# Mixture of experts on one core: GpSimd copies each overflow block's first-layer weights into a buffer at fixed addresses, and the 1/64 scale moves into the output pair

### Which function is being tuned?

```python
logits = silu(x @ rw1 + rb1) @ rw2 + rb2
k_logits, k_index = top_k(logits, 2)
k_prob = softmax(k_logits)
for e in range(8):                     # w1[e]: 256x1024, w2[e]: 1024x256
    we = sum(where(k_index == e, k_prob, 0), axis=-1)
    out = out + we[:, None] * (silu(x @ w1[e] + b1[e]) @ w2[e] + b2[e])
```

### What does the change do?

GpSimd, after its last split, reads how many overflow blocks there are, and for each reads the owner and copies the two float16 parts of that expert's first-layer weights (2 x 128 x 2048) into one of the three stages of the ring, now free. TensorE's hidden matmuls of an overflow block wait for the copy and read from the stage, at addresses fixed in the program; the output matmuls read as before. The factor 1/64 moves from the block weights (`wslot`) to the two operations that form the output pair.

```diff
@@ -211,6 +211,8 @@
 
             at = 2 * (part * DC * HID + start)
             return wp_bytes[:, expert, at:at + 2 * n].rearrange("p e n -> p (e n)").bitcast(F16)
+
+        first_ring = stage[:, :, :].rearrange("p s n -> p (s n)").bitcast(F16).rearrange("p (s l n) -> p s l n", s=STAGE, l=2)
 
         rh = wp[:, E - 1].rearrange("p l n -> p (l n)").rearrange("p (l c n) -> p l c n", l=2, c=HC)
 
@@ -312,7 +314,7 @@
         xg_done = sem("xg_done")
         xg_out = sem("xg_out")
         turn_done = sem("turn_done")
-        wslot_sum = sem("wslot_sum")
+        first_copied = sem("first_copied")
         turn_out = sem("turn_out")
         h_done = sem("h_done")
         h_act = sem("h_act")
@@ -525,6 +527,26 @@
                 if k in LOW_BY_POOL:
                     split(k)
 
+
+            def copy_first(b):
+
+                expert = pool.value_load(owner[0:1, b - E:b - E + 1], min_val=0, max_val=E - 1)
+                if b - E >= STAGE:
+                    pool.wait_ge(h_done, 2 * (b - STAGE + 1))
+                for l in range(2):
+                    pool.tensor_copy(first_ring[:, (b - E) % STAGE, l, :],
+                                     weights(bass.ds(expert, 1), l, 0, DC * HID)).then_inc(first_copied, 1)
+
+            for k in LOW_BY_DVE:
+                wait_low_part(pool, k)
+            for k in LOW_BY_POOL:
+                wait_low_part(pool, k)
+            pool.wait_ge(owner_ready, 1)
+            extras = pool.value_load(owner[0:1, EXTRA:], min_val=0, max_val=EXTRA)
+            for b in range(E, NBLK):
+                with pool.If(extras > b - E):
+                    copy_first(b)
+
         @block.tensor
         def _(pe):
             pe.wait_ge(consts, 2)
@@ -882,6 +904,11 @@
                                   start=(t == 0), stop=(t == NT - 1))
                 m.then_inc(turn_done, 1)
 
+            def first_weights(b, l, start):
+                if b >= E:
+                    return first_ring[:, (b - E) % STAGE, l, start:start + P]
+                return weights(expert(b), l, start, P)
+
             def hidden_chunk(b, hc):
 
                 half, i = divmod(hc, 4)
@@ -889,13 +916,15 @@
                     pe.wait_ge(xg_out, b + 1)
                     wait_high_part(pe, 2 * min(b, E - 1) + 1)
                     wait_low_part(pe, 2 * min(b, E - 1) + 1)
+                    if b >= E:
+                        pe.wait_ge(first_copied, 2 * (b - E + 1))
                 if i == 0 and b:
                     pe.wait_ge(h_lo, 2 * (b - 1) + half + 1)
                 n = 0
                 for dc in range(DC):
                     for wl, xl in ((1, 0), (0, 1), (0, 0)):
                         m = pe.matmul(ps[:, 2 + half, i * P:(i + 1) * P],
-                                      weights(expert(b), wl, dc * HID + hc * P, P), xg[:, b % 2, xl, dc, :],
+                                      first_weights(b, wl, dc * HID + hc * P), xg[:, b % 2, xl, dc, :],
                                       start=(n == 0), stop=(n == 5))
                         n += 1
                 if i == 3:
@@ -1452,9 +1481,7 @@
                 if b >= 4:
                     dve.wait_ge(sum_done, b - 3)
                 dve.tensor_copy(onehotT[:, b % 4, :], ps[:, 6, 0:2 * P].bitcast(F16))
-                dve.tensor_reduce(wslot[:, b:b + 1], ps[:, 6, 2 * P:2 * P + 2], AX.X, ALU.add).then_inc(wslot_sum, 1)
-                dve.wait_ge(wslot_sum, b + 1)
-                dve.tensor_scalar(wslot[:, b:b + 1], wslot[:, b:b + 1], 1 / WSCALE, None, ALU.mult).then_inc(turn_out, 1)
+                dve.tensor_reduce(wslot[:, b:b + 1], ps[:, 6, 2 * P:2 * P + 2], AX.X, ALU.add).then_inc(turn_out, 1)
 
             def hidden(b):
                 for half in range(2):
@@ -1471,9 +1498,10 @@
                 dve.wait_ge(y_act, b + 1)
                 if b >= 2:
                     dve.wait_ge(sum_done, b - 1)
-                dve.tensor_copy(yp[:, b % 2, 0, :], ps[:, 4, 0:D]).then_inc(y_hi, 1)
+                dve.tensor_scalar(yp[:, b % 2, 0, :], ps[:, 4, 0:D], 1 / WSCALE, None, ALU.mult).then_inc(y_hi, 1)
                 dve.wait_ge(y_hi, b + 1)
-                dve.tensor_tensor(yp[:, b % 2, 1, :], ps[:, 4, 0:D], yp[:, b % 2, 0, :], ALU.subtract).then_inc(y_pair, 1)
+                dve.scalar_tensor_tensor(out=yp[:, b % 2, 1, :], in0=ps[:, 4, 0:D], scalar=1 / WSCALE,
+                                         in1=yp[:, b % 2, 0, :], op0=ALU.mult, op1=ALU.subtract).then_inc(y_pair, 1)
 
             def used(b):
                 return dve.If(extras > b - E) if b >= E else nullcontext()
```

### Where does the old version spend its time?

The page is one execution under the profiler, slowest core; times in us unless marked ns, Lnnn a source line. Parts: engine busy times, 40 slices in busy tenths (PEclk is TensorE's granted clock), DMA queues, the critical chain, the costliest instruction groups (busy, mean ns, idle before and its releaser), DMA issues.

```text
span 266.4 us, 7262 instructions
## 1 busy us (share of the span) xinstructions
PE 225.5 (85%) x2889; PEld 187.9 (71%) x2889; DVE 163.8 (61%) x344; ACT 131.5 (49%) x299; POOL 128.4 (48%) x98
## 2 busy tenths in 40 slices
PE   1899999999999399774993689999999998897580
PEld 1657767887787287763583578999999987786450
DVE  2966747776867232487588989858866644624312
ACT  1426866768577015553483286469674433332200
POOL 2796299968599991013010826994996000000000
PEclk9999999999999655995797569999999999999977
DMA  6839504432314224000005041584500000000002
GB/s 218 213 93 358 191 4 159 144 91 88 101 61 158 78 84 157 2 4 1 0 2 160 0 160 33 154 291 160 159 2 4 2 0 2 2 2 2 7 5 81
DMA packets 18168, 22.87 MB, mean 86 GB/s; under 512 B 3449, under 2 KB 15825, under 8 KB 18129
## 3 DMA queue, kind: packets, MB, share of 16 engines
q1 hardware_dynamic: 18130, 22.33, 25.9%
HBM read 21.79 MB, written 0.52 MB: 84 GB/s over the span
## 4 chain that ended last, share of the span: by engine, by line
PE 49%; POOL 20%; DVE 13%; issue 8%; ACT 6%; DMA 1%; PEld 0%; PEldq 0%; DVEq 0%; ACTq 0%; POOLq 0%
PE ps L897 14%; PE ps L914 12%; POOL wp L490 8%; POOL stage L488 4%; PE ps L761 4%; POOL wp L486 4%; PE ps L862 3%; PE ps L940 3%; PE ps L649 2%; PE ps L638 2%; POOL hp L490 2%; DVE we L1487 2%; DMA xs<-in_x_dram 1%; PE ps L684 1%; PE ps L586 1%
## 5 line engine op out<-in xcount | busy, mean ns | idle before, releaser
L490 POOL TENSOR_TENSOR wp<-stage,wp 128x2048 f16<-128x2048 f32 x13 | 54.9, 4222 | 1.1
L897 PE MATMUL ps<-xg,wp 128*128 128x128 f16 x576 | 40.8, 223 | 3.7 <-ACT xg L1144 2.0
L1155 ACT ACTIVATE ps<-ps,biasT 128x128 f32<-128x128 f32 x96 | 26.7, 341 | 29.3 <-PE ps L897 29.3
L897 PEld LDWEIGHTS ps<-xg,wp 128*128 128x128 f16 (+1 forms) x576 | 36.7, 100 | 5.7 <-issue 4.3
L914 PE MATMUL ps<-wp,hp 128*128 128x256 f16 (+1 forms) x288 | 37.8, 281 | 3.2 <-issue 3.0
L488 POOL TENSOR_SCALAR stage<-stage 128x2048 f32<-128x2048 f32 x14 | 27.8, 1983 | 25.2 <-ACT wp L1008 19.8
L1465 DVE CAST hp<-ps 128x512 f16<-128x512 f32 x24 | 16.5, 689 | 26.7 <-ACT ps L1155 26.6
L914 PEld LDWEIGHTS ps<-wp,hp 128*128 128x128 f16 x288 | 27.3, 100 | 7.8 <-issue 4.0
L1022 ACT ACTIVATE prob<-ps,nmax 128x256 f32<-128x256 f32 x64 | 25.1, 477 | 6.7 <-DVE nmax L1253 6.4
L1253 DVE TENSOR_REDUCE nmax<-ps 128x4 f32<-128x1024 f32 x16 | 19.5, 1222 | 11.3 <-PE ps L614 11.2
L667 PE MATMUL ps<-ident,prob 128*128 128x128 f32 x128 | 18.3, 285 | 4.6 <-DVE pT L1286 4.6
(11 more groups left out here) (192 smaller groups left out, 425.6 us busy)
## 6 DMA issues: line engine op xcount, KB each, us to landing
stage<-in_L_ffn_w_dram SPq DMA_DIRECT2D x16, 1024.0 KB, 5.4
ctx_ring<-in_ctx_dram SPq DMA_DIRECT2D x4, 512.0 KB, 5.1
stage<-in_L_ffn_rw_dram SPq DMA_DIRECT2D x1, 1024.0 KB, 7.9
xs<-in_x_dram SPq DMA_DIRECT2D x1, 512.0 KB, 3.8
out_dram<-xn SPq DMA_DIRECT2D x4, 128.0 KB, 1.8
wraw<-in_L_xattn_q_w_dram SPq DMA_DIRECT2D x1, 256.0 KB, 4.1
wraw<-in_L_xattn_k_w_dram SPq DMA_DIRECT2D x1, 256.0 KB, 4.3
wraw<-in_L_xattn_v_w_dram SPq DMA_DIRECT2D x1, 256.0 KB, 4.5
```

What stands on the lines that cost most here:

```text
L490: pool.tensor_tensor(lo, w, hi, ALU.subtract).then_inc(split_lo_p, 1)
L897: m = pe.matmul(ps[:, 2 + half, i * P:(i + 1) * P], weights(expert(b), wl, dc * HID + hc * P, P), xg[:, b % 2, xl, dc, :], start=(n == 0), ...
L1155: m = act.activation(piece, piece, ACT.Silu, bias=bias, scale=1 / WSCALE)
```

### How fast was the old version?

| what | value |
|---|---|
| time, median of 3 (lowest to highest) | 269.14 us (268.12 to 269.16) |
| the profiled execution: its own time / span in the trace | 268.11 us / 266.4 us |
| TensorE matmuls busy / weight loads busy | 225.5 us (85%) / 187.9 us (71%) |
| VectorE / ScalarE / GpSimd busy | 163.8 us (61%) / 131.5 us (49%) / 128.4 us (48%) |
| mean granted TensorE clock | 0.911 of full speed |
| share of the chain that ended last | PE 49%, POOL 20%, DVE 13%, issue 8%, ACT 6% |

### Did it help?

Run time went down by 2.8%.

The kernel after takes 261.77 us (median of 4, 260.63 to 262.43) against 269.15 us (median of 4, 268.12 to 270.59): ratio 0.9718, 95% interval 0.9657 to 0.9778. That is 6.0 to 9.2 us less. Forecast were 264.8 us and a range down to 262.4 us: the direction held, the gain came out larger than the range.

A forecast was written before the change was run, and what follows sets the result against it. TensorE was taken to set the pace, held by forming register addresses in the overflow blocks. Savings of 2.8 us in bursts and 1.5 us in the rest of the rounds, together 4.3 us, gave 264.8 us, range 262.4 to 267.0 us.

The forecast's parts named there:

- The engine is held by the forming of addresses: TensorE, overflow blocks' first layer: register-formed weight addresses set the pace; overflow round 9.8 us against about 7.6 us at fixed addresses.
- The bursts of 24 matmuls save 2.8 us: First 24 hidden matmuls of four overflow blocks: fixed addresses save 0.76 us once and 0.67 us three times.
- half of a run of 48 as the floor: TensorE's first 24 hidden matmuls: 1.35 us at fixed addresses, from 2.70 us for a block's 48.
- The rest of the round: Overflow rounds outside the burst, late start and alternating matmuls: estimated 0.5 us saved in each of the last three, 1.5 us.
- GpSimd's copies lie off the path: GpSimd, idle after 206.80 us: 1.90 us a pass, about 3.8 us a block; first weights near 209 us, wanted at 214.4 us.
- The rival in which a copy takes 9.6 us: GpSimd's copies cost 77 us in four blocks, TensorE waits, end near 305 us; no own chance given, slower overall 0.07.
- Moving the factor 1/64 into the output pair is hidden: VectorE, output operations: folding 1/64 removes one tiny instruction per block, which TensorE's pace hides; no saving counted.
- My 4.3 us: Whole predicted saving in the overflow rounds: 2.8 us from the bursts plus 1.5 us from the rest of the rounds.

### Why the direction was right and the size wrong

The main cause: 31 register operations, and one fused one, that TensorE's queue had to execute among the 48 hidden matmuls of each of four overflow blocks to form the weights' addresses. Without them the stretch from the first overflow block's hidden layer to the last output takes 31.33 us in place of 37.80 us. Fixed addresses with 124 idle register additions put back brought it to 38.09 us and the kernel to 270.03 us (before 269.18 us on the same chip). A burst below is the first 24 hidden matmuls of an overflow block, a round the time from one burst to the next.

- *The engine is held by the forming of addresses, although the clock is full.* Right. The granted clock was 1.00 in all four rounds of both kernels. With copies made but the hidden layers read through registers the time was 269.24 us; with fixed addresses and no copies 261.43 us.
- *The bursts of 24 matmuls save 2.8 us.* A little less. They fell from 2.11 and 2.02 us to 1.50 us, 2.15 us in four. A burst holds 16 of the operations, so 0.52 us is some 32 ns for each, which is the trace's time of one, and in the kernel before no instruction transfer falls into a burst. I had taken half of a run of 48 as the floor, 1.35 us; a burst after a pause takes 1.50 us.
- *The rest of the round gives 0.5 us in each of the last three rounds, 1.5 us.* This is the term that failed. The rest gave 4.3 us (6.47 less 2.15): 0.32, 0.90, 1.81 and 1.29 us in the four rounds. I had seen that an overflow round holds 1.5 us beyond the burst and credited a third of it, because output weights keep their register addresses. But those addresses cost little: the last 24 output matmuls, still register-addressed, take 2.81 us in the chain against 2.62 us at fixed addresses. Of the 4.3 us, 2.8 us are pauses and 1.5 us the part where hidden and output matmuls alternate. Pauses ahead of a burst fell from 0.98 us to 0.79 and 0.78 us and from 1.24 us to nearly nothing, the one ahead of the last output from 2.82 to 1.65 us. With the hidden layer's operations gone, the queue runs ahead, and more of what stands behind them, reads of the owner, branches, the start of the next burst, passes under matmuls: the branch that leaves the rounds began 0.8 us ahead of a combine (the matmuls that add a block's output to the sums), and not 0.1 us after its start. That branch was also shorter, 1.56 us in place of 2.70 us. In all four kernels that execute such operations, idle ones included, it took 2.70 to 3.17 us and had an instruction transfer inside it; in the three that do not it took 1.56 to 1.95 us and had none. Whether the operations or the longer code that holds them bring that transfer, no run separates. I had also never looked at the last round, the longest of the four (10.14 us, now 8.34 us).
- *GpSimd's copies lie off the path, at 1.90 us each.* Right: 1.90 us, and leaving them out changed the stretch by 0.01 us. The rival in which a copy takes 9.6 us did not occur; its price was also not what its row gives, as 789 ns for 128 elements would be 12.6 us for 2,048.
- *Moving the factor 1/64 into the output pair is hidden.* Right: alone it gave a ratio of 0.9982 (0.9960 to 1.0005).

The sum by the trace is 6.5 us, inside the measured 6.0 to 9.2 us. My 4.3 us was short by the 2.8 us of that one term, less 0.6 us of the bursts. What remains between 6.5 us and the 7.4 us of the medians is within the spread of the runs (before 268.12 to 270.59 us), and no run here tells it apart.

From the last output to the end the kernels take 14.17 us before and 14.09 us after, but by different ways. The kernel before lost 1.7 us there to the clock, which fell after the pause of 2.82 us; the kernel after keeps the clock through that output and loses about as much to a slow branch of 3.66 us that the last combine waits for (a pause of 2.08 us in place of 0.59 us). With only the code of blocks that are never run written longer, the rounds were unchanged (31.33 us) and the kernel took 265.41 us, 3.6 us more, most of it through one more slow branch at the end. So part of the measured time hangs on how the code lies, and the change moved that too: after the last output one branch is slow before (3.44 us), two after, three in that kernel.

### What carries over to other kernels?

Here a register-addressed operand was not slow to read; the register operations that form its address took TensorE's queue 32 ns each, and some 50 ns each with what they pushed back, as every branch and read behind them came late too. Count the queue's own instructions in a round, and look at all rounds, the last above all. If a spare engine can bring the data to a fixed place, two copies of 1.9 us a block off the path can buy more than the visible burst: here 6.47 us in all, of which the bursts were 2.15 us.

### What did the runs show of the hardware that was not expected?

A branch of TensorE's queue took 65 to 600 ns in most places and over 1.5 us in some. In the seven profiles, 15 took 2.70 to 3.98 us, and each had exactly one transfer of the instruction queue q8 in its time; the three of 1.56, 1.67 and 1.95 us had none. With only the code of unused blocks written longer, a branch at 254.9 us took 3.19 us, and these rows of the DMA view from 254.8 to 258.2 us show one packet, of instructions:

```profile
DMA packets 1, 0.02 MB, mean 5 GB/s; under 512 B 0, under 2 KB 0, under 8 KB 0
...
q8 instruction: 1, 0.02, 2.5%
```

The Trainium skill, page "Runtime: NRT & Kernel Launch", section "Instruction fetch mechanics", says that a taken branch to a target outside the code held at that moment forces a DMA fetch before execution goes on. This trace agrees: a jump of 3.19 us with one instruction transfer inside it and no other transfer. That transfer accounts for some 1.4 us of it, an estimate from its 2.5% of 16 DMA engines' time over 3.4 us.

Also not expected: the trace named GpSimd's copy as what ended a pause of 0.79 us, and the same pause stood in the kernel without copies.
